# First MLP layer of a spectral block: input divided as 128 and 64 rows instead of 96 and 96, with DMAs that change partitions; x1's statistics, the squares and two orders moved

## The chip, the cores and the metric

The kernel runs on all 8 cores of one Trainium2 chip, one launch. The metric is the device time in microseconds of the slowest core: before the change a median of 832.99 over three runs (832.05 to 833.27).

## The reference, cut to what matters

Sixteen images of 32 by 32 pixels and 384 channels pass two residual blocks. The first is the one that the change touches:

```python
h = einsum('bhwc,cm->bhwm', groupnorm(x), w_pw1)         # 384 -> 768 channels
h = star_scale * maximum(h, 0) ** 2 + star_bias
f = rfft2(h)                                             # 32 x 17 frequencies
f = f.reshape(B, H, 17, 8, 96)                           # 8 blocks of 96 channels
o1r = relu(xr @ w1[0] - xi @ w1[1] + b1[0])              # first MLP layer, complex
o1i = relu(xi @ w1[0] + xr @ w1[1] + b1[1])
o2  = softshrink(complex (o1r + i o1i) @ w2 + b2)        # second MLP layer
x1  = x + (irfft2(o2) + h) @ w_pw2                       # 768 -> 384 channels
```

The second block takes statistics of x1, gates four small 3x3 convolutions and adds the result. Its convolution part runs for two images per core.

## The kernel before, in words

Each core works through six images in turn (four for the gates, then two of its own), called image 0 to image 5 below. For one image:

- `pw1`: 16 products with w_pw1 (each 9 matmuls of 384 columns). ScalarE applies the relu, GpSimd squares (`square`), VectorE adds and subtracts rows in pairs (`fold_rows`).
- `transform`: 12 groups of the discrete Fourier transform, T0 to T11, four f32 matmuls of 136 columns each. The first six stand between the `pw1` products, T6 to T11 in pairs inside units 1, 2 and 3 of the MLP. A group's result leaves PSUM by a ScalarE copy (`fold_copy`) and two VectorE operations (`fold`, L1136 and L1138); the next group waits for the second one (`fold_sb`), as all share two PSUM banks. VectorE then finishes the even groups into `spec` (`fold_even`), GpSimd the odd ones (`fold_odd`).
- `spec` holds per block of 96 channels (a slot) the real and the imaginary part side by side in 96 partitions. Six slots are finished in place with 128 channels, and `move_spectrum`, a DMA of the SP queue, takes the upper 32 partitions to the two remaining slots.
- The MLP runs in 8 units u = 0 to 7: two blocks by one half of the frequencies (288 columns in even units, 256 in odd ones). A unit's first layer has 192 inputs (96 real, 96 imaginary) and 192 outputs per block. `layer1_x` gives 128 outputs of one block, in one of two banks (6 and 7), and `layer1_y` the last 64 outputs of both blocks, side by side, in the bank that `layer1_x` of the first block has used; it waits until ScalarE's relu has emptied that (`mid_sb`). Between the two calls of `layer1_x` and `layer1_y` stands an odd transform group in units 1 to 3 only. ScalarE writes relu and its upper part (`hidden`), GpSimd the rest (`mid_lo`). The second layer of unit u is run in unit u+1 (`layer2_x`, `layer2_y`), its soft shrinkage on VectorE in unit u+2 (`shrunk`, L1161 and L1165).
- After unit 7 come two frequency groups of the product with w_pw2 (`pw2_first`, 9 matmuls each) that fill the time until the last second layer, and then the others. They read `mix_lo`, which GpSimd makes after `mid_lo` of unit 7.
- Queues: each engine and SP keep the order in which the code issues. The order is written by hand in each engine's `iteration`. In image 0, SP loads w_pw2 after all of `pw1` and before the first `move_spectrum`.

In image 1 and later VectorE also takes the statistics of the previous image's x1 (`bn_x1`, six operations of L1203, and `aggregate`), one before and five after the last `fold_rows`, ahead of the fold of T6.

f32 matmuls show in the trace as two records each. The lines to keep in mind: L619 transform, L639 `layer1_x`, L649 `layer1_y`, L669 to L671 and L682 second layer, L702 to L704 w_pw2.

Of the kernel before, what the change touches and what calls it, by code (L numbers as in the profile page):

```python
# [6 lines left out]
F32 = mybir.dt.float32  # L7
# [6 lines left out]
P = 128  # L14
# [162 lines left out]
def build(nc, x, w_pw1, star, mlp1_in, mlp2_in, w_pw2, c1w, c1b, clw, clb, c2, gate_w, gate_b, tables, stencils, out, at):  # L177
    with ExitStack() as ctx:
# [20 lines left out]
        w1 = sb("w1", [BS, NB, 3, BS])  # L199
        w1_of = [w1[:, :, 1 - r:3 - r].rearrange("p k a o -> p k (a o)") for r in range(2)]  # L200
# [26 lines left out]
        mix_hi = nc.alloc_sbuf_tensor_at("mix_hi", [P, 2 * HT, WF, 2, H], F32R, offset=mix_at)  # L227
        mid_hi = [nc.alloc_sbuf_tensor_at(f"mid_hi_{late}", [P, 2, 3, HALF], F32R, offset=mix_at + late * HT * MIX_TILE * 4)
# [94 lines left out]
        pw1_ps, relu_sb, square_sb = sem("pw1_ps"), sem("relu_sb"), sem("square_sb")  # L323
# [9 lines left out]
        spec_moved = [[sem(f"spec_moved_{m}_{j}") for j in range(HT)] for m in range(2)]  # L333
        pieces_moved = [sem(f"pieces_moved_{half}") for half in range(2)]
# [18 lines left out]
        NCONST = 5 + 4 + 4 * len(PAIRS) + 2 + 2 * len(PAIRS) + 2 + 4  # L353
# [108 lines left out]

        block = ctx.enter_context(nc.Block())
# [15 lines left out]
        def _(sp):  # L479
# [10 lines left out]
            sp.dma_start(w1_of[0], mlp1_in[0:BS].rearrange("p k a o -> p k (a o)")).then_inc(const_in, 16)  # L490
# [34 lines left out]

            def move_last(b, m):
# [7 lines left out]
            for b in range(NI):  # L534
# [34 lines left out]
        def _(pe):  # L569
# [54 lines left out]
            def layer1_x(b, u, i):  # L624
# [5 lines left out]
                if kb % HB == HT:  # L630
                    for moved in spec_moved[kb // HB]:
                        pe.wait_ge(moved, 16 * (b + 1))
# [4 lines left out]
                o = l1_bank[c % 2][:, 0:hi - lo]  # L637
                for r in range(2):
                    t = mm(o, w1_of[r][:, kb, 0:P], spec[:, slot(kb), r, lo:hi], start=(r == 0), stop=(r == 1))  # L639
                t.then_inc(l1_ps, 1)  # L640

            def layer1_y(b, u):
# [4 lines left out]
                for r in range(2):  # L647
# [1050 lines left out]
```

## Time and profile before

| | |
|---|---|
| median of 3 runs | 832.99 us |
| profiled execution, its own time | 830.21 us |
| its span on the cores | 825.6 to 828.1 us |
| busy share TensorE / VectorE / GpSimd / ScalarE | 93 / 72 / 47 / 37 % |
| TensorE's granted clock, mean | 0.993 |

The span is what the trace covers; the time has 2.1 us around it. Times inside the trace are counted from the span's start, on the slowest core, core 2. A steady image takes some 124 us; the steady-state rows are those of image 2, whose MLP begins at 317.42 us. A "slot" below is the time that one record of a f32 matmul takes the array.

### The profile page before, as it was taken

The page shows a single profiled execution, that of the slowest core. Times are in us where ns is not written, and L with a number is a line of the kernel's source. Part 1 is how long each engine was busy: PE and PEld are TensorE (multiplying, and loading weights), DVE is VectorE, ACT ScalarE, POOL GpSimd, SP SyncE. Part 2 cuts the span into 40 slices and gives each one's busy share as a digit, 9 for nine tenths or more (in the row PEclk, how much of TensorE's full clock was granted, in tenths as well). Part 3 has the DMA queues.
Part 4 walks back from the last instruction along what each step waited for, and adds up shares of the span by engine and source line. Part 5 has one row for each costly group of instructions (what it writes and reads, how often), then busy time and mean ns, then how long its engine had stood idle before and what let it go on. Part 6 is the DMA issues. An engine that isn't in the chain of part 4 may idle for free.

```text
span 827.9 us, 13332 instructions; the slowest of 8 cores (825.6 to 828.1 us)
## 1 busy us (share of the span) xinstructions
PE 767.1 (93%) x4846; PEld 651.1 (79%) x4846; DVE 595.5 (72%) x1419; ACT 308.7 (37%) x629; POOL 391.6 (47%) x552
## 2 busy tenths in 40 slices
PE   1979899999999999999999999999999999999986
PEld 1967669897779897779897779897778898777953
DVE  5678867468977468977468977468977578975455
ACT  2345441424451424451424451424451424453112
POOL 1448646156546156546156546156546156646000
PEclk9999999999999999999999999999999999999989
DMA  9512100420300430300420300420300420030004
GB/s 238 96 33 75 34 2 21 154 83 15 98 21 21 153 84 15 97 21 21 154 83 14 98 22 21 158 79 14 98 21 21 153 77 21 21 98 21 8 1 152
DMA packets 31667, 54.15 MB, mean 65 GB/s; under 512 B 9812, under 2 KB 21268, under 8 KB 31476
## 3 DMA queue, kind: packets, MB, share of 16 engines
q1 hardware_dynamic: 31604, 53.31, 22.1%
q8 instruction: 39, 0.64, 0.3%
q14 instruction: 24, 0.20, 0.1%
HBM read 32.25 MB, written 11.01 MB: 52 GB/s over the span
## 4 chain that ended last, share of the span: by engine, by line
PE 63%; DVE 17%; issue 6%; POOL 6%; DMA 3%; ACT 3%; SPq 1%; DVEq 0%; POOLq 0%; ACTq 0%
PE bank L619 6%; PE bank L639 5%; PE bank L702 5%; PE bank L704 5%; PE bank L703 5%; PE bank L649 4%; PE bank L590 4%; PE bank L592 4%; PE bank L591 4%; PE bank L682 4%; POOL mix_lo L1598 4%; PE bank L751 3%; PE bank L791 3%; PE bank L669 2%; DVE stat L1203 2%
## 5 line engine op out<-in xcount | busy, mean ns | idle before, releaser
L1576 POOL TENSOR_TENSOR hid<-hid 128x384 f32<-128x384 f32 x96 | 89.7, 938 | 193.8 <-ACT hid L968 193.8
L1591 POOL TENSOR_TENSOR mid_lo<-mid,mid_hi 128x288 fp32r<-128x288 f32 (+1 forms) x144 | 111.5, 780 | 131.3 <-ACT mid_hi L1000 128.6
L702 PE MATMUL bank<-w_pw_hi,mix_hi 128*128 128x384 f32 x288 | 100.2, 348 | 7.0 <-POOL mix_lo L1598 7.0
L1598 POOL TENSOR_TENSOR mix_lo<-mix_soft,mix_hi 128x512 fp32r<-128x512 f32 x72 | 90.5, 1293 | 30.3 <-ACT mix_hi L1011 30.3
L619 PE MATMUL bank<-tab,hid 128*128 128x136 f32 x576 | 82.2, 285 | 18.4 <-DVE mix L1138 15.4
L639 PE MATMUL bank<-spec,w 96*128 96x288 f32 (+1 forms) x384 | 98.4, 399 | 0.0
L704 PE MATMUL bank<-w_pw_hi,mix_lo 128*128 128x384 f32 x288 | 96.8, 336 | 0.0
L703 PE MATMUL bank<-w_pw_lo,mix_hi 128*128 128x384 f32 x288 | 96.8, 336 | 0.0
L619 PEld LDWEIGHTS bank<-tab,hid 128*128 128x128 f32 x576 | 72.1, 190 | 31.0 <-issue 21.3
L590 PE MATMUL bank<-w_pw_hi,xn_hi 128*128 128x384 f32 x264 | 93.2, 353 | 0.0
L592 PE MATMUL bank<-w_pw_hi,xn_lo 128*128 128x384 f32 x264 | 88.7, 336 | 0.0
L591 PE MATMUL bank<-w_pw_lo,xn_hi 128*128 128x384 f32 x264 | 88.6, 336 | 0.0
L968 ACT ACTIVATE hid<-bank 128x384 f32<-128x384 f32 x96 | 47.1, 491 | 101.8 <-PE bank L592 95.1
L1126 DVE TENSOR_TENSOR hid<-hid 128x384 f32<-128x384 f32 x48 | 35.3, 736 | 64.9 <-POOL hid L1576 64.4
L639 PEld LDWEIGHTS bank<-spec,w 96*128 96x128 f32 x384 | 69.4, 189 | 15.7 <-issue 4.4
L998 ACT ACTIVATE mid<-bank,bias1x 128x288 f32<-128x288 f32 (+1 forms) x96 | 46.8, 488 | 82.3 <-PE bank L639 82.3
L1165 DVE SCALAR_TENSOR_TENSOR mix_soft<-bank,below_at,mix_soft 96x288 f32<-96x288 f32 (+1 forms) x144 | 71.6, 497 | 5.1
L1161 DVE SCALAR_TENSOR_TENSOR mix_soft<-bank,bias,spec 96x288 f32<-96x288 f32 (+1 forms) x144 | 70.4, 489 | 3.2 <-PE bank L682 3.2
L985 ACT ACTIVATE mix<-bank 128x272 f32<-128x272 f32 x72 | 28.7, 398 | 101.7 <-PE bank L619 101.6
L702 PEld LDWEIGHTS bank<-w_pw_hi,mix_hi 128*128 128x128 f32 x288 | 54.1, 188 | 12.8 <-POOL mix_lo L1598 8.1
L1000 ACT ACTIVATE mid_hi<-mid 128x288 fp32r<-128x288 f32 (+1 forms) x144 | 62.0, 431 | 4.6
L669 PE MATMUL bank<-mid_hi,w2x_hi 128*96 128x288 f32 (+1 forms) x192 | 59.3, 309 | 3.9 <-POOL mid_lo L1591 1.6
(181 smaller groups left out, 1632.6 us busy)
## 6 DMA issues: line engine op xcount, KB each, us to landing
xin<-in_x SPq DMA_DIRECT2D x33, 512.0 KB, 6.7
by_row<-mix SPq DMA_DIRECT2D x40, 192.0 KB, 5.3
spec<-by_row SPq DMA_DIRECT2D x40, 192.0 KB, 3.9
spec<-spec SPq DMA_DIRECT2D x36, 136.0 KB, 2.3
mix_soft<-spec SPq DMA_DIRECT2D x36, 72.0 KB, 2.0
mix_soft<-spec SPq DMA_DIRECT2D x36, 64.0 KB, 2.0
x_last<-in_x SPq DMA_DIRECT2D x3, 512.0 KB, 6.9
out<-xin SPq DMA_DIRECT2D x6, 256.0 KB, 2.2
```

The lines of the kernel that those rows point to most:

```text
L590: mm(o, hi, w_pw1_hi[:, k, cols], start=(k == 0), stop=False)
L591: mm(o, hi, w_pw1_lo[:, k, cols], start=False, stop=False)
L592: i = mm(o, xn_lo[:, k, t], w_pw1_hi[:, k, cols], start=False, stop=(k == KC - 1))
L619: i = mm(col_bank[t // 2][:, t % 2 * 2 * NFOLD:(t % 2 + 1) * 2 * NFOLD], hid_m[m][:, 2 * t + 1 - parity, j * P:(j + 1) * P], fold_table_sb ...
L639: t = mm(o, w1_of[r][:, kb, 0:P], spec[:, slot(kb), r, lo:hi], start=(r == 0), stop=(r == 1))
L669: mm(o, w2x_hi[:, kb, cols], upper, start=True, stop=False)
L702: mm(o, hi, w_pw2_hi[:, k, :], start=(k == 0), stop=False)
L703: mm(o, hi, w_pw2_lo[:, k, :], start=False, stop=False)
L704: t = mm(o, lo, w_pw2_hi[:, k, :], start=False, stop=(k == 2 * HT - 1))
L1576: g.tensor_tensor(r, r, r, ALU.mult).then_inc(square_sb, 1)
L1591: g.tensor_tensor(mid_lo[at_], mid[at_], mid_hi[u // 4][at_], ALU.subtract).then_inc(mid_lo_sb, 1)
L1598: g.tensor_tensor(kept_of(mix_lo[tile], half), kept_of(mix_soft[tile], half), kept_of(mix_hi[:, tile], half), ALU.subtract).then_inc(mix_s ...
```

## The change

The 192 inputs of a block are divided as 128 and 64. A slot of `spec` gets the first 32 imaginary channels in partitions 96 to 127 (`move_part`), and the last 64 imaginary channels of two blocks lie side by side in the 128 partitions of a new tensor `rest` (`move_rest`). `layer1_x` is then one matmul of 128 rows per block, and `layer1_rest` adds two of 64 rows, one per block, in different banks; `layer1_y` is two matmuls of 128 rows and two of 64, all in one bank. The weights come as `w1x` and `w1y` in 18 more small DMAs. Besides: the square of one relu tile per image (and four more in image 0) goes from GpSimd to ScalarE; x1's statistics are spread over units 0 and 1; in unit 3 the fold of T10 goes ahead of a soft shrinkage; the two first w_pw2 groups go through the three input tiles alternately (`pw2_two`), and one of GpSimd's `mixed_lo` goes ahead of unit 7's `hidden_lo`.

```diff
+            def move_rest(b, kb):
+                p, i = pair_of(kb)
+                if p == 2:
+                    sp.wait_ge(l1_ps, 3 * UNITS * b + 6)
+                sp.dma_start(rest[p][i * YB:(i + 1) * YB, :], spec_sb_all[P - BS:BS, slot(kb), 1, :]).then_inc(rest_moved[p], 16)
+            def move_part(b, kb):
+                m, j = divmod(kb, HB)
+                for moved in spec_moved[m] if j == HT else spec_moved[m][j:j + 1]:
+                    sp.wait_ge(moved, 16 * (b + 1))
+                sp.dma_start(spec_sb_all[BS:P, slot(kb), 0, :], spec_sb_all[0:P - BS, slot(kb), 1, :]).then_inc(part_moved[kb], 16)
...
-                for tile in range(HT + 1):
-                    move_spectrum(b, tile)
-                if more and b > 0:
-                    sp.wait_ge(bn2, 2 * KC * b)
-                    load(b + 1, xin, x_front)
-                for tile in range(HT + 1, 2 * HT):
-                    move_spectrum(b, tile)
+                for m in range(2):
+                    if m == 1 and more and b > 0:
+                        sp.wait_ge(bn2, 2 * KC * b)
+                        load(b + 1, xin, x_front)
+                    for j in range(HT):
+                        move_spectrum(b, HT * m + j)
+                        move_rest(b, HB * m + j)
+                        move_part(b, HB * m + j)
+                    move_part(b, HB * m + HT)
+                    move_rest(b, HB * m + HT)
...
-                for r in range(2):
-                    t = mm(o, w1_of[r][:, kb, 0:P], spec[:, slot(kb), r, lo:hi], start=(r == 0), stop=(r == 1))
-                t.then_inc(l1_ps, 1)
+                mm(l1_bank[c % 2][:, 0:hi - lo], w1x[:, kb, 0:P], spec_sb_all[:, slot(kb), 0, lo:hi], start=True, stop=False)
+
+            def layer1_rest(b, u):
+                lo, hi = SPLIT[u % 2]
+                pe.wait_ge(rest_moved[u // 2], 16 * 2 * (b + 1))
+                for i in range(2):
+                    rows_ = slice(i * YB, (i + 1) * YB)
+                    mm(l1_bank[(3 * u + i) % 2][:, 0:hi - lo], w1y[rows_, u // 2, 0:P], rest[u // 2][rows_, lo:hi],
+                       start=False, stop=True).then_inc(l1_ps, 1)
...
-                for r in range(2):
-                    for i, kb in enumerate(PAIRS[u // 2]):
-                        t = mm(l1_bank[c % 2][i * YB:(i + 1) * YB, 0:hi - lo], w1_of[r][:, kb, P:2 * BS], spec[:, slot(kb), r, lo:hi],
-                               start=(r == 0), stop=(r == 1))
+                for i, kb in enumerate(PAIRS[u // 2]):
+                    mm(l1_bank[c % 2][i * YB:(i + 1) * YB, 0:hi - lo], w1x[:, kb, P:2 * BS], spec_sb_all[:, slot(kb), 0, lo:hi],
+                       start=True, stop=False)
+                for i in range(2):
+                    rows_ = slice(i * YB, (i + 1) * YB)
+                    t = mm(l1_bank[c % 2][rows_, 0:hi - lo], w1y[rows_, u // 2, P:2 * BS], rest[u // 2][rows_, lo:hi],
+                           start=False, stop=True)
                 t.then_inc(l1_ps, 1)
...
+            def pw2_two(b):
+                pe.wait_ge(mid_sb, 3 * UNITS * (b + 1))
+                if b == 0:
+                    pe.wait_ge(w_pw2_sb, 2 * HT)
+                for k in range(HT):
+                    for i in FIRST_ORDER[0:2]:
+                        pw2_part(b, i, k)
...
+                if on_scalar(b, n):
+                    act.wait_ge(relu_sb, 2 * NT * b + n + 1)
+                    fn(hid_m[m][:, t, :], hid_m[m][:, t, :], ACT.Square).then_inc(square_act_sb, 1)
...
+                    for group in group_of(u, 0) if u == 3 else ():
+                        fold(b, *group)
                     if u >= 2:
                         shrunk(b, 4 * (u - 2))
...
+                    if u == 7:
+                        mixed_lo(b, 3, slice(0, 1))
                     hidden_lo(b, u)
...
                     if u == 7:
-                        mixed_lo(b, 3)
+                        mixed_lo(b, 3, slice(1, HT))
                         mixed_lo(b, 2)
```

`on_scalar(b, n)` is true for the last of the 16 relu tiles, and in image 0 for tiles 1, 3, 5 and 7 too.

TensorE, unit 0 of image 0, before (L639 `layer1_x`, L649 `layer1_y`, L619 the transform group that opens unit 1):

```order
L639 MATMUL bank6<-spec,w1 128x288 [waits spec_sb_even,spec_sb_odd,setup_act,const_in]
L639 MATMUL bank6<-spec,w1 128x288
L639 MATMUL bank7<-spec,w1 128x288 [waits spec_sb_odd,spec_sb_even]
L639 MATMUL bank7<-spec,w1 128x288
L649 MATMUL bank6<-spec,w1 64x288 [waits mid_sb]
L649 MATMUL bank6<-spec,w1 64x288 x3
L619 MATMUL bank4<-tab,hid1 128x136 [waits fold_sb,hid_ready]
```

The same place in the changed kernel (L672 `layer1_x`, L680 `layer1_rest`, L689 and L693 `layer1_y`, L656 the transform):

```order
L672 MATMUL bank6<-spec,w1x 128x288 [waits spec_sb_odd,spec_sb_even,part_moved_0,setup_act,const_in]
L672 MATMUL bank7<-spec,w1x 128x288 [waits part_moved_1,spec_sb_odd,spec_sb_even]
L680 MATMUL bank6<-rest_0_51,w1y 128x288 [waits rest_moved_0]
L680 MATMUL bank7<-rest_0_51,w1y 128x288
L689 MATMUL bank6<-spec,w1x 64x288 [waits mid_sb]
L689 MATMUL bank6<-spec,w1x 64x288
L693 MATMUL bank6<-rest_0_51,w1y 64x288 x2
L656 MATMUL bank4<-tab,hid1 128x136 [waits fold_sb,hid_ready]
```

Bank 6 was complete before the second block's matmuls began; now it is complete with `layer1_rest`, behind them, and the matmuls that wait for its relu come next.

SP's queue in image 0, before, from the load of w_pw2 (L540) on (L523 `move_spectrum`):

```order
L540 DMA xn_place_67<-in_w_pw2 128x2304 [waits pw1_ps]
L523 DMA spec<-spec 32x1088 [waits spec_sb_odd,spec_sb_even] x6
L531 DMA mix_soft_0_59<-spec 32x576 [waits soft_sb]
```

And now (L574 the load, L540 `move_spectrum`, L551 `move_rest`, L558 `move_part`):

```order
L574 DMA xn_place_71<-in_w_pw2 128x2304 [waits pw1_ps]
L540 DMA spec<-spec 32x1088 [waits spec_sb_odd,spec_sb_even]
L551 DMA rest_0_51<-spec 64x544
L558 DMA spec<-spec 32x544 [waits spec_moved_0_0]
L540 DMA spec<-spec 32x1088 [waits spec_sb_odd,spec_sb_even]
L551 DMA rest_0_51<-spec 64x544
L558 DMA spec<-spec 32x544 [waits spec_moved_0_1]
```

Each `move_part` waits on the queue until the `move_spectrum` two places ahead has landed, and the next tile's DMAs stand behind it.

VectorE around the last `fold_rows` of image 1 (L1126, L1128), before: the statistics of x1 (L1203, L1217) and the fold of T6 (L1136, L1138).

```order
L1203 BN_STATS stat<-xin 128x6 [waits x1_ready]
L1126 TENSOR_TENSOR hid1<-hid1 128x384 [waits square_sb]
L1128 SCALAR_TENSOR_TENSOR hid1<-hid1 128x384 [waits sum_sb]
L1203 BN_STATS stat<-xin 128x6 [waits x1_ready] x5
L1217 BN_AGGR mv<-stat 128x2 [waits bn2]
L1217 BN_AGGR mv<-stat 128x2 x2
L1136 TENSOR_TENSOR mix<-bank4,mix 128x272 [waits copy_sb]
L1138 TENSOR_TENSOR mix<-bank4,mix 128x272 [waits fold_step]
```

The same place now (L1257 statistics, L1180 and L1182 `fold_rows`, L1190 and L1192 the folds of T6 and then T7):

```order
L1257 BN_STATS stat<-xin 128x6 [waits x1_ready] x2
L1180 TENSOR_TENSOR hid1<-hid1 128x384 [waits square_act_sb,square_sb]
L1182 SCALAR_TENSOR_TENSOR hid1<-hid1 128x384 [waits sum_sb]
L1257 BN_STATS stat<-xin 128x6 [waits x1_ready]
L1190 TENSOR_TENSOR mix<-bank4,mix 128x272 [waits copy_sb]
L1192 TENSOR_TENSOR mix<-bank4,mix 128x272 [waits fold_step]
L1257 BN_STATS stat<-xin 128x6 [waits x1_ready] x2
L1190 TENSOR_TENSOR mix<-bank4,mix 128x272 [waits copy_sb]
L1192 TENSOR_TENSOR mix<-bank4,mix 128x272 [waits fold_step]
```

One statistic instead of five and an aggregate stands between `fold_rows` and the fold of T6; the last statistic and the aggregate follow T7's `fold_even`.

## Rows read from the trace of the kernel before

**Rows 1.** The page, part 1: busy time, share of the span and instructions.

```profile
PE 767.1 (93%) x4846; PEld 651.1 (79%) x4846; DVE 595.5 (72%) x1419; ACT 308.7 (37%) x629; POOL 391.6 (47%) x552
```

**Rows 2.** TensorE's waits, whole span: us in total, times, longest.

```profile
PE bank L619 <- DVE mix L1138: 15.4, 15, 1.8
```

**Rows 3.** Timeline of TensorE, image 2: start, us, instruction, count [idle before].

```profile
320.79 1.19 PE L619 MATMUL bank<-tab,hid 128*128 128x136 f32 x8
325.03 1.17 PE L619 MATMUL bank<-tab,hid 128*128 128x136 f32 x8 [1.31 <-DVE mix L1138]
...
329.87 1.19 PE L619 MATMUL bank<-tab,hid 128*128 128x136 f32 x8
330.90 2.10 PE L639 MATMUL bank<-spec,w 96*128 96x288 f32 x8
332.84 1.09 PE L619 MATMUL bank<-tab,hid 128*128 128x136 f32 x8
...
340.81 1.16 PE L619 MATMUL bank<-tab,hid 128*128 128x136 f32 x8 [0.44 <-DVE mix L1138]
...
345.64 2.21 PE L639 MATMUL bank<-spec,w 96*128 96x288 f32 x8
347.78 1.19 PE L649 MATMUL bank<-spec,w 96*64 96x288 f32 x8
348.90 0.36 PE L669 MATMUL bank<-mid_hi,w2x_hi 128*96 128x256 f32 x1
...
351.00 0.33 PE L669 MATMUL bank<-mid_hi,w2x_hi 128*96 128x256 f32 x1 [0.41 <-POOL mid_lo L1591]
```

**Rows 4.** Timeline of ScalarE, unit 4 of image 2.

```profile
346.92 0.50 ACT L998 ACTIVATE mid<-bank,bias1x 128x288 f32<-128x288 f32 x1 [2.96 <-PE bank L639]
```

**Rows 5.** Timeline of VectorE, units 0 to 2 of image 2.

```profile
320.66 3.05 DVE L1203 BATCH_NORM_STATS2 stat<-xin 128x6 f32<-128x512 f32 x5
...
324.44 0.44 DVE L1138 TENSOR_TENSOR mix<-bank,mix 128x272 f32<-128x272 f32 x1
...
332.06 0.44 DVE L1138 TENSOR_TENSOR mix<-bank,mix 128x272 f32<-128x272 f32 x1
```

**Rows 6.** Busy time per engine, units 2 to 4 of image 2.

```profile
331.60:350.80 19.20, 18.38 (x127) 13.65 (x125) 18.60 (x44) 9.46 (x21) 11.26 (x21) 1.00 0.34 105
```

**Rows 7.** Timelines of TensorE and GpSimd after unit 7, image 2.

```profile
370.17 0.41 PE L702 MATMUL bank<-w_pw_hi,mix_hi 128*128 128x384 f32 x1 [0.46 <-POOL mix_lo L1598]
...
373.19 0.34 PE L702 MATMUL bank<-w_pw_hi,mix_hi 128*128 128x384 f32 x1
...
374.75 0.28 PE L669 MATMUL bank<-mid_hi,w2x_hi 128*96 128x256 f32 x1
...
368.75 7.50 POOL L1598 TENSOR_TENSOR mix_lo<-mix_soft,mix_hi 128x512 fp32r<-128x512 f32 x6
```

**Rows 8.** Timeline of TensorE, image 0.

```profile
41.37 1.19 PE L619 MATMUL bank<-tab,hid 128*128 128x136 f32 x8 [1.84 <-DVE hid L1128]
...
60.03 2.11 PE L639 MATMUL bank<-spec,w 96*128 96x288 f32 x8
...
63.19 1.19 PE L619 MATMUL bank<-tab,hid 128*128 128x136 f32 x8
...
67.57 1.17 PE L619 MATMUL bank<-tab,hid 128*128 128x136 f32 x8 [1.46 <-DVE mix L1138]
```

**Rows 9.** SP, image 0; DMA issues to 60 us, then 300 to 350 us.

```profile
57.76 16.52 SPq L523 DMA_DIRECT2D spec<-spec  x4
...
spec<-spec SPq DMA_DIRECT2D x1, 136.0 KB, 5.9
...
spec<-spec SPq DMA_DIRECT2D x6, 136.0 KB, 2.3
```

**Rows 10.** Busy time and granted clock, two stretches near the end (columns as Rows 6).

```profile
796.00:800.00 4.00, 1.04 (x8) 0.77 (x6) 2.09 (x10) 0.68 (x1) 0.55 (x1) 0.83 0.00 0
800.90:805.10 4.20, 4.20 (x6) 1.48 (x7) 1.44 (x3) 0.00 (x0) 0.00 (x0) 0.50 0.00 0
```

The columns of Rows 6 and 10 are: stretch, its length, busy time (and instructions) of TensorE's matmuls, its weight loads, VectorE, ScalarE and GpSimd, then the granted clock, the DMA share and GB/s.

More of the change, by code:

```diff
@@ L227, in build @@
         mix_hi = nc.alloc_sbuf_tensor_at("mix_hi", [P, 2 * HT, WF, 2, H], F32R, offset=mix_at)
+        REST = 2 * 3 * HALF
+        rest = [nc.alloc_sbuf_tensor_at(f"rest_{p}", [P, NF], F32, offset=o)
+                for p, o in enumerate((mix_at + REST * 4, mix_at + (REST + NF) * 4, mix_at + REST * 4, hid0_at + 2 * MIX_TILE * 4))]
         mid_hi = [nc.alloc_sbuf_tensor_at(f"mid_hi_{late}", [P, 2, 3, HALF], F32R, offset=mix_at + late * HT * MIX_TILE * 4)
@@ L333, in build @@
         spec_moved = [[sem(f"spec_moved_{m}_{j}") for j in range(HT)] for m in range(2)]
+        part_moved, rest_moved = [sem(f"part_moved_{kb}") for kb in range(NB)], [sem(f"rest_moved_{p}") for p in range(len(PAIRS))]
         pieces_moved = [sem(f"pieces_moved_{half}") for half in range(2)]
@@ L461, in build, with on_scalar, squared_by @@
         OUTPUTS = [(j, k, half) for j in range(OWN) for half in range(2) for k in range(KC)]
+        def on_scalar(b, n):
+            return n == 2 * NT - 1 or b == 0 and n < NT and n % 2 == 1
+        def squared_by(scalar, b, n):
+            per_image = [sum(on_scalar(a, t) == scalar for t in range(2 * NT)) for a in range(b)]
+            return sum(per_image) + sum(on_scalar(b, t) == scalar for t in range(n + 1))
         block = ctx.enter_context(nc.Block())
@@ L629, in layer1_x @@
                     pe.wait_ge(done, 2 * HT * b + tile_of(kb) + 1)
-                if kb % HB == HT:
-                    for moved in spec_moved[kb // HB]:
-                        pe.wait_ge(moved, 16 * (b + 1))
+                pe.wait_ge(part_moved[kb], 16 * (b + 1))
                 if c >= 2:
@@ L898, in iteration @@
                         layer1_x(b, u, 1)
+                        layer1_rest(b, u)
                     for group in group_of(u, 1):
@@ L902, in iteration @@
                         layer1_y(b, u)
-                    for j in range(2) if last else ():
-                        pw2_first(b, j)
+                    if last:
+                        pw2_two(b)
                     for i in range(4) if u > 0 else ():
@@ L1430, in iteration @@
                         fold_rows(b, n)
-                    if tail and n == 2 * NT - 2:
-                        bn_x1(b - 1, 0)
+                    for i in range(2) if tail and n == 2 * NT - 2 else ():
+                        bn_x1(b - 1, i)
                 for u in range(UNITS + 1):
@@ L1443, in iteration @@
                         own_bias(own, small_bank)
-                    for group in group_of(u, 0):
+                    for group in group_of(u, 0) if u != 3 else ():
                         fold(b, *group)
@@ L1454, in iteration @@
                             fold_rows(b, 2 * NT - 1)
-                            bn_x1(b - 1, 1)
-                            for n in range(2, 2 * KC):
-                                bn_x1(b - 1, n)
-                            aggregate(b - 1, bn2, mv2)
+                            bn_x1(b - 1, 2)
+                        if u == 1:
+                            bn_x1(b - 1, 3)
+                            bn_x1(b - 1, 4)
                     elif u == 0:
@@ L1591, in hidden_lo, with mixed_lo @@
                     g.tensor_tensor(mid_lo[at_], mid[at_], mid_hi[u // 4][at_], ALU.subtract).then_inc(mid_lo_sb, 1)
-            def mixed_lo(b, v):
+            def mixed_lo(b, v, some=slice(0, HT)):
                 before = HT * {3: 0, 2: 1, UNITS - 2: 2, UNITS - 1: 3}[v]
-                for n, (tile, half) in enumerate(splits_of(v)):
+                for n, (tile, half) in list(enumerate(splits_of(v)))[some]:
                     pool.wait_ge(mix_hi_sb, SPLITS * b + before + n + 1)
```

41 lines of the change are left out of this document (24 added, 17 removed).

## The prediction

> **What bounds the kernel now.** I read the page first: TensorE is busy for 93% of the span [rows 1], so nearly every slot that it does without would be time, if what it waits for keeps up. Next its list of waits: apart from the start and the tail, the transform group behind VectorE's fold is the largest, 15.4 us in 15 waits [rows 2]. Then the timeline of one steady image, to see where in the units these waits stand [rows 3], and the busy time of the stretch behind them: from unit 2 to the end of unit 4 VectorE is busy 18.60 of 19.20 us [rows 6]. In that stretch VectorE, not TensorE, sets the pace; the wait before the last second-layer product of unit 4 (0.41 us at 351.00) ends 0.15 us after a soft shrinkage, as the transform at 325.03 starts 0.15 us after its fold's end at 324.88 [rows 3, 5].
>
> **What a slot and a change of shape cost.** Eight records of `layer1_x` between two transforms take 332.84 - 330.90 = 1.94 us, so a slot is 0.243 us at 288 columns [rows 3]. In unit 4, between row-tiled second-layer products and column-tiled `layer1_y`, the same eight take 2.14: 0.20 more. `layer1_y` has eight records in pairs, so four slots (0.97), and takes 1.12: 0.15 more. So an excursion into another tile shape costs about 0.14 us, entry and start. In the Trainium skill, "TensorEngine Tiling (Array Packing)", section Key Properties, a change of tiling mode drains the array; the trace agrees, with these 0.14 us.
>
> **The change in a unit without a transform inside (0, 4, 5, 6, 7).** Before: 348.90 - 345.64 = 3.26 us from `layer1_x` to the second layer [rows 3]. Now `layer1_x` has 4 slots and `layer1_rest` 2 (its two matmuls lie in different rows and banks, as those of L682, which run in pairs): 2 slots or 0.49 us less, and one excursion more. But both banks are complete only at the end of `layer1_rest`, and `layer1_y` waits for the relu of the first. Start of unit + 0.10 + 0.97 + 0.14 + 0.49 = 1.70 when the rest ends. ScalarE's relu began at 346.92 [rows 4], 0.21 after the fourth slot's end (345.64 + 0.10 + 0.97 = 346.71), so now at +1.91; it takes 0.50, and 0.1 passes to TensorE: `layer1_y` starts at +2.51, where before it started at +2.14. It then costs 1.12, plus one more excursion (0.14), since it passes from 128 rows by 64 columns to 64 by 64. The second layer starts at +3.77: 0.51 us later than before. In the shorter half likewise. What is behind the wait on TensorE is the whole second layer. The saved slots are thus lost here; the relu had been hidden by the second block's matmuls.
>
> **Units 1 to 3 (images 1 to 5).** Unit 0 ends 0.4 later (0.51, less about 0.1 that T6 gains as its last rows are squared earlier, on ScalarE; my estimate). T7 started 325.03 - 320.79 = 4.24 us after T6, behind five statistics (3.05 us) [rows 3, 5]. With these spread it waits only for T6's own chain: 332.06 + 0.44 - 329.87 = 2.63, plus 0.15, so 2.78 [rows 3, 5]. T7 comes 4.24 - 2.78 - 0.4 = 1.06 earlier. Behind it VectorE sets the pace, its work is the same, and its chain starts with the fold of T8: after T7 the excursion more in `layer1_y` takes 0.14, so it starts 0.91 earlier. In unit 3 the fold of T10 is put first, which takes the 0.44 at 340.81 away from TensorE [rows 3], but not work from VectorE: it idles 0.27 until ScalarE's copy of T10 is there, and ends unit 4's shrinkages 0.91 - 0.27 = 0.65 to 0.7 earlier. I take **-0.70** at the end of unit 4. The slots that units 1 to 4 save show as waits for VectorE. If VectorE were not the bound, unit 4 would end 1.0 to 1.5 earlier.
>
> **Units 5 to 7:** 3 x 0.51 = **+1.54**. VectorE has slack again there.
>
> **The two w_pw2 groups.** From 370.17 less its wait of 0.46 to 374.75 are 5.04 us for 18 matmuls [rows 7]; the last nine take 374.75 - 373.19 = 1.56, so 0.173 each, and 18 with one entry 3.2. The waits are for `mix_lo`, which GpSimd makes one in 7.50/6 = 1.25 us while TensorE used one per 0.52. One `mix_lo` is now ready early, and each serves two groups (1.04 us): the second is due 1.04 after the first product and made by then. **-1.84**.
>
> Sum for each of images 1 to 4: -0.70 + 1.54 - 1.84 = -1.0, together **-4.0**. In image 5 the waits before the two groups are shorter (0.45 us for `mix_lo`), so -0.70 + 1.54 - about 0.9 = **0**.
>
> **Image 0.** The four squares on ScalarE take most of the 1.84 at 41.37 away [rows 8], and I take 1.9 earlier for the start of unit 0: 58.15 instead of 60.03, and SP's load of w_pw2 and its first `move_spectrum` from 57.76 to 55.9 too. That DMA lands 5.9 us after issue, since it lies behind the load [rows 9]: 61.8. Only then is `move_part` of the first block issued, and only after that, at about 62.4, the spectrum of the second block, which lands 2.3 later [rows 9] at 64.7, and then its part, by the same 2.3 (it has half the bytes, and may take less) at 67.0. Before, `layer1_x` waited for none of these. Unit 0's second block starts at 67.0, its rest 0.6 later, and with the relu's path and `layer1_y` (0.1 + 0.5 + 0.2 + 0.5 + 0.1, then 1.26) T6 comes at 70.3 instead of 63.19. T7, which waited for VectorE, comes at 70.3 + 2.78 = 73.1 instead of 67.57: **+5.5** [rows 8]. TensorE has then idled some 6 us. Where it was busy 1.04 of 4 us before 800, the granted clock after it was 0.50 (its level of 1.2 GHz) for 4.2 us [rows 10]. Half the clock after 67.0 adds nothing, if it doesn't fall, up to 2.1 (the array's work until T6, doubled); I take 1.5, as this idle time is the longer one. Units 5 to 7 and the w_pw2 groups give -0.3. Image 0: **+6.7**.
>
> **Sum:** -4.0 + 0 + 6.7 = +2.7 on the profiled execution's 830.21. It stands 2.8 under the median of the runs, so I predict 832.99 + 2.7 = **835.7**. The 18 more weight DMAs queue on SP during `pw1` of image 0, which hides them; the first `move_spectrum` was issued at 57.76 [rows 9], long behind them. Were they late for the first MLP unit, they would add to image 0's wait for its parts nothing, since that is longer.
>
> **Rivals.** A change within 0.2% (1.7 us) can't be told from none.
>
> 1. *VectorE isn't the bound in units 2 to 4*, because its operations shrink when GpSimd's work lies elsewhere. Then the gain of T7 and the 0.44 stay and slots count: 0.8 to 1.5 more per image over five, and half of the excursions' price, 827 to 831: faster. For it: many of its folds differ by a factor of two in length. Against it: 18.60 of 19.20 busy. It decides if unit 4 ends more than 1.2 us earlier. Chance 0.20.
> 2. *The added changes of shape cost nothing* between tiled shapes: 0.14 x 4 units and some of the others, 3 to 4 us in all: 831.5 to 832.5, no change. No row shows a step from one tiled shape to another. Chance 0.15.
> 3. *Image 0's DMAs cost less*, as the load doesn't hold them: 4 less, 831: faster. Rows 9 speak against it. Chance 0.10.
> 4. *`layer1_y`'s two 64 by 64 products don't run side by side*, as they are in different rows but one bank. L682's pair writes two banks; no row shows one bank. Two slots more in each unit, 0.46 x (4 units and some of 1 to 3) x 6 = 11 to 15: 847 to 850. In the same page of the Trainium skill, section Gotcha 1: PSUM Pressure, different row tiles can't use one bank at once; by it this rival would hold. The same goes for a `move_part` that lands late in every image. Chance 0.12.
> 5. My forecast, 833 to 838: 0.43.
>
> **Range and chances.** 829 to 842 leaves out most of rival 4 and the far end of rival 1. The forecast's own range is 833 to 838. Faster by over 0.2%: rival 1, rival 3: with a little of the others 0.32. Same: rival 2 and the lower end of the forecast, 0.23. Slower 0.45.
>
> **What would show it.** Right: `layer1_y` in units 0, 4, 5, 6, 7 waits for ScalarE's relu, some 0.6 us; T7 stands 2.8 after T6; no wait in the w_pw2 groups; in image 0 a wait of 5 us or more for `part_moved`. Wrong: records of L693 that start one after another; unit 4 of image 2 without a wait for VectorE; image 0's MLP starting on time.

## The result

The changed kernel takes 835.61 us (median of 5 runs, 835.04 to 836.24) against 832.65 us (5 runs of the kernel before on the same chip): ratio 1.0038, 95% interval 1.0024 to 1.0053, so about 3 us slower. Its profiled execution has cores of 828.2 to 833.6 us, mean 831.0; those of before 825.6 to 828.1, mean 827.2. Some executions of a kernel fall into a slower state of the chip, whatever the kernel; the times and ratios in this document leave them out.

**Where the time went, by image.** Starts of stages are read from the timelines of TensorE on all eight cores; the median core is given, in us from the span's start.

| start of | before | after | shift |
|---|---|---|---|
| image 0, unit 0 | 60.27 | 64.94 | +4.7 |
| image 0, unit 1 | 64.46 | 75.23 | +10.8 |
| image 1 | 156.70 | 165.25 | +8.6 |
| image 2 | 281.25 | 288.59 | +7.3 |
| image 3 | 405.70 | 412.36 | +6.7 |
| image 4 | 529.97 | 535.58 | +5.6 |
| image 5 | 655.45 | 659.72 | +4.3 |
| last conv2 group | 821.53 | 826.50 | +5.0 |

Image 0 loses 8.6, images 1 to 4 win back 4.3, image 5 and the tail lose 0.7 up to the last matmul. The two traces are 5 us apart where the medians are 3 apart: the profiled execution of the kernel before took 830.21 us, 2.4 under its median, and that of the changed kernel 835.61, which is its median.

The page has the answer to [rows 1]: TensorE's busy time hasn't fallen, though two of the eight slots that `layer1_x` took in each unit are gone.

```profile
PE 767.4 (92%) x4846; PEld 626.6 (75%) x4846; DVE 593.9 (71%) x1419; ACT 307.7 (37%) x640; POOL 384.5 (46%) x542
```

The list of TensorE's waits (us in total, times, longest) answers to [rows 2]. The wait behind VectorE's fold fell from 15.4 us in 15 to 4.4 in 4; two new waits stand above it, one for ScalarE's relu and one for the moves (of its 9.5 us, 8.3 are in image 0).

```profile
PE bank L689 <- ACT mid L1050: 17.2, 30, 0.6
...
PE bank L672 <- DMA spec<-spec: 9.5, 4, 6.7
...
PE bank L656 <- DVE mix L1192: 4.4, 4, 2.4
...
PE bank L713 <- DVE mix_soft L1219: 2.3, 6, 0.4
```

Next the timeline of TensorE in image 3, which no transfer disturbs on this core: T6 and T7, the start of unit 2 and of its second layer, unit 4, and the two w_pw2 groups (for [rows 3] and [rows 7]).

```profile
454.36 1.19 PE L656 MATMUL bank<-tab,hid 128*128 128x136 f32 x8
...
457.14 1.16 PE L656 MATMUL bank<-tab,hid 128*128 128x136 f32 x8
...
463.15 1.13 PE L672 MATMUL bank<-spec,w1x 128*128 128x288 f32 x4
...
467.36 0.36 PE L713 MATMUL bank<-mid_hi,w2x_hi 128*96 128x256 f32 x1
...
477.74 1.24 PE L672 MATMUL bank<-spec,w1x 128*128 128x288 f32 x4
478.90 0.76 PE L680 MATMUL bank<-rest,w1y 64*128 64x288 f32 x4
480.25 0.70 PE L689 MATMUL bank<-spec,w1x 128*64 128x288 f32 x4 [0.58 <-ACT mid L1050]
480.88 0.70 PE L693 MATMUL bank<-rest,w1y 64*64 64x288 f32 x4
481.51 0.36 PE L713 MATMUL bank<-mid_hi,w2x_hi 128*96 128x256 f32 x1
...
483.20 0.33 PE L713 MATMUL bank<-mid_hi,w2x_hi 128*96 128x256 f32 x1 [0.38 <-DVE mix_soft L1219]
...
503.46 0.44 PE L746 MATMUL bank<-w_pw_hi,mix_hi 128*128 128x384 f32 x1
...
506.68 0.28 PE L713 MATMUL bank<-mid_hi,w2x_hi 128*96 128x256 f32 x1
```

In the kernel before, the second layer of unit 2 (image 2) begins here:

```profile
334.98 0.36 PE L669 MATMUL bank<-mid_hi,w2x_hi 128*96 128x256 f32 x1
```

ScalarE's timeline for the relu of unit 4 (for [rows 4]), and the busy time of units 2 to 4 (for [rows 6], same columns):

```profile
479.69 0.50 ACT L1050 ACTIVATE mid<-bank,bias1x 128x288 f32<-128x288 f32 x1 [3.78 <-PE bank L680]
```

```profile
463.85:483.00 19.15, 18.27 (x127) 11.87 (x125) 18.30 (x45) 8.97 (x21) 10.81 (x21) 1.00 0.49 138
```

The reader is to see: T7 stands 2.78 us after T6; `layer1_x` to the second layer takes 481.51 - 477.74 = 3.77 where it took 3.26; the idle time lies in front of `layer1_y`, released by the relu; the two w_pw2 groups take 3.22 without a wait. In unit 2, where a transform stands before `layer1_y`, neither kernel has a listed wait (idle time is listed from 0.15 us on), and from the unit's start to its second layer the changed one takes 467.36 - 463.15 = 4.21 for 334.98 - 330.90 = 4.08: the two slots saved (0.49) are gone, and 0.62 has come in changes of shape.

Image 0 (for [rows 8]), then SP's timeline there and how long the moves issued from 50 to 60 us took to land (for [rows 9]), and the granted clock:

```profile
57.67 1.17 PE L656 MATMUL bank<-tab,hid 128*128 128x136 f32 x8 [2.44 <-DVE mix L1192]
65.56 1.30 PE L672 MATMUL bank<-spec,w1x 128*128 128x288 f32 x2 [6.73 <-DMA spec<-spec]
68.48 1.30 PE L672 MATMUL bank<-spec,w1x 128*128 128x288 f32 x2 [1.61 <-DMA spec<-spec]
...
71.63 1.23 PE L689 MATMUL bank<-spec,w1x 128*64 128x288 f32 x4 [0.59 <-ACT mid L1050]
...
73.94 2.18 PE L656 MATMUL bank<-tab,hid 128*128 128x136 f32 x8
75.91 1.24 PE L672 MATMUL bank<-spec,w1x 128*128 128x256 f32 x4
...
77.72 0.96 PE L656 MATMUL bank<-tab,hid 128*128 128x136 f32 x6
```

```profile
55.27 0.33 SPq L574 DMA_DIRECT2D xn_place<-in_w_pw  x1
56.13 0.57 SPq L540 DMA_DIRECT2D spec<-spec  x1
...
63.42 0.55 SPq L558 DMA_DIRECT2D spec<-spec  x1
64.08 0.53 SPq L540 DMA_DIRECT2D spec<-spec  x1
...
66.42 0.51 SPq L558 DMA_DIRECT2D spec<-spec  x1
```

```profile
spec<-spec SPq DMA_DIRECT2D x1, 136.0 KB, 7.3
```

```profile
59.30:76.30 17.00, 8.53 (x25) 4.41 (x26) 5.79 (x12) 2.80 (x7) 7.54 (x10) 0.50 0.40 111
```

Both blocks wait, the first until its part lands, the second for a chain of two moves behind it; from then on the records of the first layer and T6 take about twice as long, at a granted clock of 0.50 (1.2 GHz). It is at 0.50 from 59.3 to 76.3 us on this core, so it fell when the wait of 6.73 us, which begins at 58.8, had just begun, behind two earlier waits for VectorE (0.55 and 2.44 us).

The second of those is 0.7 us longer than in the kernel before, where T5, the last transform ahead of unit 0, waits 1.75 us. T5 waits for the fold of T4, and that for ScalarE's copy of T4. Ahead of this copy ScalarE changes the sign of some of the first layer's weights: in one instruction before (L1049), in two now (L1101, L1102), as the weights lie in two tensors. The added one takes 0.52 us; that it makes most of the longer wait is read from the order of the trace, and no run takes it away alone. TensorE and ScalarE before, then ScalarE now:

```profile
59.03 1.17 PE L619 MATMUL bank<-tab,hid 128*128 128x136 f32 x8 [1.75 <-DVE mix L1138]
```

```profile
52.78 0.84 ACT L1049 ACTIVATE w<-w 96x768 f32<-96x768 f32 x1
```

```profile
50.85 0.85 ACT L1101 ACTIVATE w1x<-w1x 32x768 f32<-32x768 f32 x1
51.73 0.52 ACT L1102 ACTIVATE w1y<-w1y 128x384 f32<-128x384 f32 x1
```

### The profile page after: what moved, and what is told of

The parts are those of the page before. It is cut to its first block, busy times and chain, and to the rows that moved or that the text cites. A ratio compares the mean times of both kernels' runs of the same rounds, so it can differ in the third digit from the quotient of the medians.

```text
span 833.6 us, 13552 instructions; the slowest of 8 cores (828.2 to 833.6 us)
## 1 busy us (share of the span) xinstructions
PE 767.4 (92%) x4846; PEld 626.6 (75%) x4846; DVE 593.9 (71%) x1419; ACT 307.7 (37%) x640; POOL 384.5 (46%) x542
## 4 chain that ended last, share of the span: by engine, by line
PE 69%; DVE 13%; issue 6%; DMA 5%; ACT 3%; POOL 2%; SPq 1%; DVEq 0%; POOLq 0%; ACTq 0%
PE bank L656 7%; PE bank L746 5%; PE bank L748 5%; PE bank L747 5%; PE bank L726 4%; PE bank L672 4%; PE bank L627 4%; PE bank L629 4%; PE bank L628 3%; PE bank L799 3%; PE bank L680 3%; PE bank L713 3%; PE bank L689 3%; PE bank L839 3%; PE bank L693 3%
## 5 line engine op out<-in xcount | busy, mean ns | idle before, releaser
L1637 POOL TENSOR_TENSOR hid<-hid 128x384 f32<-128x384 f32 x86 | 79.4, 923 | 193.1 <-ACT hid L1017 193.1
L656 PE MATMUL bank<-tab,hid 128*128 128x136 f32 x576 | 83.5, 288 | 6.0 <-DVE mix L1192 4.4
L656 PEld LDWEIGHTS bank<-tab,hid 128*128 128x128 f32 x576 | 72.5, 192 | 19.9 <-issue 16.3
L1180 DVE TENSOR_TENSOR hid<-hid 128x384 f32<-128x384 f32 x48 | 32.0, 667 | 64.0 <-POOL hid L1637 57.7
L672 PE MATMUL bank<-spec,w1x 128*128 128x288 f32 (+1 forms) x192 | 57.1, 416 | 9.5 <-DMA spec<-spec 9.5
L1190 DVE TENSOR_TENSOR mix<-bank,mix 128x272 f32<-128x272 f32 x72 | 31.3, 434 | 43.4 <-ACT mix L1037 43.3
L713 PE MATMUL bank<-mid_hi,w2x_hi 128*96 128x288 f32 (+1 forms) x192 | 59.3, 309 | 2.7 <-DVE mix_soft L1219 2.3
L1063 ACT ACTIVATE mix_hi<-mix_soft 128x512 fp32r<-128x512 f32 x72 | 40.0, 618 | 46.7 <-DVE mix_soft L1233 45.7
```

The costliest lines, as they stand in the source:

```text
L656: i = mm(col_bank[t // 2][:, t % 2 * 2 * NFOLD:(t % 2 + 1) * 2 * NFOLD], hid_m[m][:, 2 * t + 1 - parity, j * P:(j + 1) * P], fold_table_sb ...
L672: mm(l1_bank[c % 2][:, 0:hi - lo], w1x[:, kb, 0:P], spec_sb_all[:, slot(kb), 0, lo:hi], start=True, stop=False)
L713: mm(o, w2x_hi[:, kb, cols], upper, start=True, stop=False)
L1637: g.tensor_tensor(r, r, r, ALU.mult).then_inc(square_sb, 1)
```

## The experiments

All ratios are to the kernel before, measured on the same chip. Times an image are the median core's start of image 5 less its start of image 1, divided by 4.

| kernel | us | ratio (95%) | image 1 starts | an image |
|---|---|---|---|---|
| before | 832.7 to 833.6 | 1 | 156.7 | 124.7 |
| after | 835.61 | 1.0038 (1.0024 to 1.0053) | 165.3 | 123.6 |
| pw2_only | 822.12 | 0.9866 (0.9845 to 0.9886) | 154.5 | 122.8 |
| stats_only | 821.28 | 0.9857 (0.9834 to 0.9880) | 153.4 | 123.4 |
| squares_only | 827.18 | 0.9933 (0.9917 to 0.9949) | 153.5 | 124.3 |
| division_only | 854.46 | 1.0254 (1.0234 to 1.0274) | 171.0 | 126.3 |
| no_division | 810.26 | 0.9727 (0.9707 to 0.9748) | 150.7 | 121.3 |
| load_later | 833.25 | 0.9999 (0.9988 to 1.0011) | 161.2 | 123.8 |
| moves_batched | 832.13 | 0.9975 (0.9949 to 1.0000) | 161.5 | 123.7 |
| rest_first | 822.83 | 0.9874 (0.9860 to 0.9888) | 162.8 | 121.4 |
| interleaved | 830.24 | 0.9962 (0.9948 to 0.9975) | 165.0 | 122.4 |
| combined | 818.34 | 0.9824 (0.9806 to 0.9843) | 157.4 | 121.4 |
| rest_split | 848.57 | 1.0190 (1.0168 to 1.0212) | 166.7 | 125.8 |

**One part at a time.** The first three keep the kernel before and take one part each.

pw2_only:

```diff
+            def pw2_two(b):
...
+                for k in range(HT):
+                    for i in FIRST_ORDER[0:2]:
+                        pw2_part(b, i, k)
...
+                        mixed_lo(b, 3, slice(1, HT))
```

> The kernel before, with one part of the change alone: the first two w_pw2 groups of an image taken tile by tile (pw2_two), one mix_lo made ahead of the last unit's mid_lo, and the column transforms waiting for only as many w_pw2 results as they read. My theory (the term of the forecast): the 18 matmuls take 3.2 us instead of 5.04, -1.84 us in images 0 to 4 and -0.9 in image 5, so -8 to -10 us: 823 to 825. Rival: what follows the two groups (the second-layer products of the last unit, conv1, the third group) waits for ScalarE's relu, GpSimd or VectorE instead and takes most of it back: 829 to 832. Telling: L669's and the third group's waits behind the two.

The run has the changed wait of the column transforms too. Measured: -1.34%, 11.2 us, a bit over the high end. Images 1 to 4 gain 1.9 each (124.7 to 122.8). Of the rival nothing shows.

stats_only has the hunks on `bn_x1`, on the fold of unit 3 and on `on_scalar`, and squares_only the last of these alone (in image 0 it takes four more squares, tiles 1, 3, 5 and 7, not three):

```diff
+                if on_scalar(b, n):
+                    act.wait_ge(relu_sb, 2 * NT * b + n + 1)
+                    fn(hid_m[m][:, t, :], hid_m[m][:, t, :], ACT.Square).then_inc(square_act_sb, 1)
```

> The kernel before, with x1's statistics spread over units 0 and 1, the fold of T10 put ahead of the shrinkage in unit 3, and the squares of one row tile an image (and three more in image 0) on ScalarE; no division, no change of the w_pw2 groups. My theory: T7 comes 2.78 us after T6 instead of 4.24, VectorE then sets the pace to the end of unit 4, which comes 1.46 - 0.27 = 1.2 us earlier: -6 us for five images, and -1.9 for image 0's squares: 824 to 826. Rival 1 of the prediction (VectorE isn't the bound in units 2 to 4): also the 0.44 us of unit 3 counts, unit 4 ends 1.5 to 1.9 earlier, 821 to 823. Second rival: the work of VectorE is the same, so the wait only moves to units 1 to 3 and nothing is gained beyond image 0: 830 to 832.

> The kernel before with the squares of the last row tile of each image, and of three more in image 0, on ScalarE instead of GpSimd, and nothing else of the change. My theory (the forecast's term for image 0): the transforms of image 0 no longer wait for GpSimd's squares, unit 0 starts 1.9 to 2.7 us earlier; in the other images 0.1 for T6, which VectorE's five statistics take back: 829.5 to 831. Rival: it has no part in it (0), and image 0's gain in the kernel with the statistics spread came from their spread: 832 to 833.

Measured: -11.9 us and -5.6 us, both more than I expected. The squares bring image 1's start forward by 3.2 us (I had 1.9 to 2.7) and take 0.4 us off each of images 1 to 4, since T6 and the transforms behind it come earlier; the spread statistics and the fold in front add 0.9 an image. The time of stats_only lies in the range of rival 1, but that alone doesn't decide, as the squares gave more than either had. From unit 0 to unit 5 of image 3 it takes 33.59 us where the kernel before takes 35.07, 1.48 less, and squares_only has 0.48 of that (34.59). What decides is the start of unit 3 to that of unit 5: 13.84 in stats_only, 14.02 in squares_only. "VectorE is the bound" had this stretch 0.27 longer, rival 1 had it 0.44 shorter; it is 0.18 shorter, between the two.

division_only has the hunks on `w1x`, `rest`, the moves and the first layer:

```diff
-                    t = mm(o, w1_of[r][:, kb, 0:P], spec[:, slot(kb), r, lo:hi], start=(r == 0), stop=(r == 1))
+                mm(l1_bank[c % 2][:, 0:hi - lo], w1x[:, kb, 0:P], spec_sb_all[:, slot(kb), 0, lo:hi], start=True, stop=False)
+            def layer1_rest(b, u):
```

> The kernel before, with the first MLP layer's division into 128 and 64 rows alone, its DMAs and its weights. My theory: unit 0 and units 5 to 7 of each image cost 0.51 us more each, units 1 to 4 hide theirs behind VectorE: +2.05 in each of six images, +12; image 0 starts its MLP some 9 us late behind the load of w_pw2; DMA waits of a us or two in all: +20 to +24, 853 to 857. The record of the changed kernel alone (835.6) would say the division costs +3 only if the other two parts gave nothing. Rival: the other two parts gave little, and this kernel shows 836 to 842. Second rival: only image 0 costs, and the relu's waits stand where TensorE had waited anyway: 840 to 844.

> The changed kernel without the division: the first MLP layer as before, with the w_pw2 groups and the statistics of the changed kernel. My theory: the two gains lie in different stretches and add up: 832.6 - 9 - 8 = 815 to 818. Rival: they overlap, as the one ends where VectorE's shrinkages end, and the sum is the larger of the two: 822 to 825. The difference between this kernel and the changed one (835.6) is the price of the division with the rest in place: 18 to 20 us by my theory, 11 to 13 by the rival.

Measured: the division alone costs 2.54%, 21.2 us, as expected: 14.3 in image 0 and 1.6 in each of images 1 to 4. The other two parts alone give -11.2 - 11.9 = -23.1, and together, as no_division, -22.7: they add up, and the rival that they overlap is out. no_division is 5 us below the range that I expected, as both parts gave more than I had put. With them in place the division costs 1.0038 - 0.9727 = 3.1%, 25.9 us (I had 18 to 20), of which 165.3 - 150.7 = 14.6 in image 0, and an image costs 2.3 more instead of 1.6. It is dearer there because in the kernel before T7's wait behind five statistics covered most of unit 0's delay: from unit 0 to unit 5 of image 3 the division adds 0.02 us to the kernel before and 0.68 to no_division. TensorE's list of waits in no_division has no line for a relu of the first layer:

```profile
PE bank L628 <- DVE mix L1155: 5.1, 5, 1.7
...
PE bank L678 <- DVE mix_soft L1182: 2.7, 7, 0.4
```

**Image 0.** load_later and moves_batched change SP's order in the changed kernel.

```diff
-                    sp.wait_ge(pw1_ps, 2 * NT)
-                    sp.dma_start(w_pw2_in, w_pw2).then_inc(w_pw2_loaded, 16)
...
                         move_part(b, HB * m + j)
+                        if (b, m, j) == (0, 0, 1):
+                            sp.wait_ge(pw1_ps, 2 * NT)
+                            sp.dma_start(w_pw2_in, w_pw2).then_inc(w_pw2_loaded, 16)
```

> The changed kernel with one edit: SP's load of w_pw2 in image 0 is issued behind the moves of the first two blocks, not ahead of the first. My theory: image 0's wait comes from that load, as its part of the first block, and SP's queue behind it, waited for a move that landed behind the load. The first move then lands some 2 us after issue, not 7, and the second block's layer1_x starts some 4 to 5 us earlier (64 instead of 68.5), with less of the half clock behind it: 829 to 831.5, -4 to -6 us. The chain of four moves, each waiting for the last, stays. Rival: the moves take as long by themselves (small packets), and the second block starts within 1.5 us of where it does: 834 to 836.

In moves_batched the load stands after tile 2's part, and tiles 0 and 1 are moved thus:

```diff
+                    for j in range(2):
+                        move_spectrum(b, HT * m + j)
+                        move_rest(b, HB * m + j)
+                    for j in range(2):
+                        move_part(b, HB * m + j)
```

> The changed kernel with the load of w_pw2 behind all of the first half's tile moves, and SP's order changed in every image: the spectrum and the rest of tiles 0 and 1, then the parts of both, so that the second block's spectrum no longer stands behind the first block's part. My theory: image 0's second block starts at about 60.5 to 62, 7 to 8 us earlier than 68.5; with the clock 8 to 10 us in all: 825.5 to 828. In steady images the first parts land later, but tile 1 is done some us ahead of the first unit, which hides it; a wait of layer1_x there would show as 0.3 to 1 us per image and leave 829 to 832 (the rival).

Measured: -3.2 us and -5.2 us against the changed kernel (0.39% and 0.63%); both short of the expectation, and their intervals overlap. By the traces they are the same: image 1 starts at 161.2 and 161.5, and an image takes what it takes in the changed kernel, within 0.2 us. TensorE's timeline in load_later shows the first block at its time and the second 4.2 us earlier than 68.48:

```profile
59.19 1.16 PE L673 MATMUL bank<-spec,w1x 128*128 128x288 f32 x2
64.29 1.30 PE L673 MATMUL bank<-spec,w1x 128*128 128x288 f32 x2 [3.94 <-DMA spec<-spec]
```

So the load is the cause of 4 us of the wait, and the rival is out: the first move no longer stands behind the load, neither on SP's queue nor on its way. What stays is seen in moves_batched, in SP's timeline, TensorE's, and the granted clock behind:

```profile
59.29 0.54 SPq L540 DMA_DIRECT2D spec<-spec  x1
59.88 0.59 SPq L551 DMA_DIRECT2D rest<-spec  x1
60.51 1.65 SPq L558 DMA_DIRECT2D spec<-spec  x2
```

```profile
57.47 2.05 PE L661 MATMUL bank<-tab,hid 128*128 128x136 f32 x8 [2.43 <-DVE mix L1197]
62.75 2.27 PE L677 MATMUL bank<-spec,w1x 128*128 128x288 f32 x4 [3.23 <-DMA spec<-spec]
```

```profile
57.60:71.20 13.60, 9.79 (x33) 5.73 (x34) 7.38 (x17) 3.12 (x7) 9.05 (x14) 0.50 0.23 56
```

Tile 1's spectrum is complete at 59.3 only, and two moves in a row stand behind it. ScalarE's second instruction for the weights (0.5 us) stands ahead of the fold that tile 1 needs, here too.

The clock is at half with the shortened wait as well, and here it fell at 57.6, before TensorE waited for any move: T5 already takes 2.05 us where it takes 1.17 in the changed kernel. So the wait for the moves isn't shown to be what makes the clock fall. The kernels that keep the old first layer have a granted clock of 1.00 up to the end of unit 0 on every core, and T5 waits 1.75 us in them instead of 2.4; no run has the shorter wait before T5 together with the moves, so what lowers the clock stays open. In both kernels unit 0 takes 4.28 us from `layer1_y` to unit 1, as in the changed kernel; in image 3, at full clock, it is 2.30.

**The relu.** rest_first and interleaved leave the DMAs and change TensorE's order.

```diff
-                        layer1_x(b, u, 0)
-                        layer1_x(b, u, 1)
                         layer1_rest(b, u)
+                        layer1_x(b, u, 0)
+                        layer1_x(b, u, 1)
```

> The changed kernel with layer1_rest ahead of the two layer1_x in every unit: it opens both banks, and each block's 128-row matmul closes its own, so that ScalarE's relu of the first block runs beside the second block's matmul, as before the change. Same matmuls, same number of them. My theory: the relu (0.5 us and its paths), bared by layer1_rest, is what cost the saved slots. First bank complete at start + 1.1 instead of 1.7, layer1_y at + 1.9 instead of 2.5: 0.6 us less in unit 0 and units 5 to 7, also one change of shape less there; unit 4's is hidden by VectorE. 2.4 us in each of six images, -12 to -16: 819.5 to 823.5. Rival: ScalarE would be late anyway (its queue holds mid_hi and the folds' copies), or the changes of shape make up the 0.5 us: then 831 to 835.

```diff
+                    if 5 <= u < UNITS:
+                        layer2_x(b, u - 1, 0)
                     if not last:
                         layer1_y(b, u)
```

> The changed kernel with the first of the previous unit's second-layer products (3 matmuls, 0.73 us) put between layer1_rest and layer1_y in units 5, 6 and 7, so that TensorE has work while ScalarE makes the relu. It adds one change of shape a unit. My theory: 0.6 us of wait goes, 0.1 to 0.15 comes for the change of shape, so -0.45 x 3 x 6 = -8: 826.5 to 829. Rival: layer1_y's own relu comes later and the next unit's first layer1_x, which needs its bank, or the second layer, which waits for mid_lo, waits instead: 833 to 837.

Measured: rest_first -13.6 us against the changed kernel (1.64%), as expected, and interleaved -6.3 (0.76%), where I had -8. Unit 4 of image 3 in rest_first, TensorE and ScalarE:

```profile
470.75 0.65 PE L681 MATMUL bank<-rest,w1y 64*128 64x288 f32 x4
471.33 1.24 PE L668 MATMUL bank<-spec,w1x 128*128 128x288 f32 x4
472.68 0.71 PE L690 MATMUL bank<-spec,w1x 128*64 128x288 f32 x4
```

```profile
472.12 0.50 ACT L1051 ACTIVATE mid<-bank,bias1x 128x288 f32<-128x288 f32 x1 [3.10 <-PE bank L668]
```

The relu begins 1.37 us into the unit instead of 1.95, beside the second block's matmul, and `layer1_y` 1.93 after the start instead of 2.51. An image takes 2.2 us less. The idle time before `layer1_y` is 472.68 - (471.33 + 1.24) = 0.11 where it was 0.58; the other 0.1 of the gain is one change of shape less. This shows the relu's wait to be what cost the units without a transform. Unit 4 doesn't get shorter by it (7.0 us in both): TensorE waits for VectorE at its end instead. In interleaved unit 5 gains 0.40 (5.92 for 6.32 us): the wait's 0.56 less a change of shape.

rest_split adds work of two known kinds:

```diff
-                        layer1_rest(b, u)
+                        layer1_rest(b, u, (0,))
...
+                        layer1_rest(b, u, (1,))
```

> The changed kernel with layer1_rest split: layer1_x(0), its rest, layer1_x(1), its rest. The two rest matmuls no longer run side by side (one slot pair more, 0.49 us at 288 columns), and there is one change of shape more each unit (0.14); the first relu starts 0.5 us earlier. My theory: in units 0, 5, 6, 7 the relu's wait (0.6) is filled by this added work, layer1_y starts at start + 2.45 instead of + 2.51: no change. In units 1 to 3 the added 0.63 us stands ahead of a transform; VectorE, whose order has that transform's fold next, idles for part of it: 0 to 0.6 us per unit, 0 to 1.8 per image. 834 to 843, most likely 838. If VectorE didn't bound units 1 to 4 at all, 0.63 in each of four units: 850. If changes of shape were free and an unpaired rest cost nothing: 824 to 828.

Measured: 1.5% over the changed kernel, 848.57 us, far above the likeliest 838 and near the 850 of "VectorE doesn't bound". Unit 4 of image 3 (TensorE, 288 columns) and the busy time of that image's units 2 to 4:

```profile
485.28 0.75 PE L672 MATMUL bank<-spec,w1x 128*128 128x288 f32 x2
485.97 0.75 PE L680 MATMUL bank<-rest,w1y 64*128 64x288 f32 x2
486.65 0.75 PE L672 MATMUL bank<-spec,w1x 128*128 128x288 f32 x2
487.33 0.75 PE L680 MATMUL bank<-rest,w1y 64*128 64x288 f32 x2
488.01 0.71 PE L689 MATMUL bank<-spec,w1x 128*64 128x288 f32 x4
```

```profile
470.20:490.70 20.50, 20.45 (x128) 12.73 (x128) 17.07 (x44) 9.53 (x21) 10.57 (x21) 1.00 0.40 123
```

Two things were wrong in that expectation. Each two slots (0.49) take 0.68, so a change between full and half rows costs 0.20 each way, not 0.14 there and back. And units 1 to 3 grew by 0.67, 0.80 and 0.53 us. Unit 4 is 0.1 shorter although its first layer has 0.2 more work: the wait for a shrinkage at its end, 0.38 in the changed kernel, is gone. So VectorE covered 0.4 us, and no more.

**combined** is rest_first with moves_batched.

> The changed kernel with both cures: layer1_rest ahead of layer1_x in each unit, and the moves batched with the load of w_pw2 behind them. My theory: they act in different places and add up: 1.0038 - 0.0164 - 0.0063 = 0.981 of the kernel before, 816 to 818.5. It stays behind the changed kernel without the division (0.973), as units 1 to 4 are VectorE's and image 0 still waits for two moves in a row behind tile 1. Rival: image 0's earlier start is lost, as in the changed kernel some of it was: 820 to 823.

Measured: 818.34 us, as expected; the two cures add up. It stays 8 us behind no_division, which is the fastest of all and beats both kernels. An image takes 121.4 in combined and 121.3 in no_division: even with the relu covered, the two slots saved in each unit (0.49 us) are paid out, in changes of shape and the rest of the relu's wait, and at the end of unit 4 in waits for VectorE (0.8 us for 0.7). Image 0 still costs 157.4 - 150.7 = 6.7 us.

## Why the prediction came out as it did

It forecast +2.7 us, and the median time rose 3.0. That is closer than its terms were, by luck twice over. Two errors cancelled: by its terms the two small parts were worth about -18 and the division about +21; they measured -22.7 and +25.9. And in the traces, whose stages the terms add up, the shift is +5.0 up to the last matmul and not +2.7: image 0 is 1.9 dearer than forecast, image 5 with the tail 0.7, images 1 to 4 gain 0.3 more.

- **Units without a transform, +0.51 each: right,** to 0.01. `layer1_y` starts at +2.51 and the second layer at +3.77, as worked out; the wait is 0.6 us in five units of each of six images. rest_first shows its cause.
- **T7 2.78 after T6: right,** 457.14 - 454.36.
- **End of unit 4, -0.70:** measured 34.23 for 35.07 from unit 0, -0.84. **The step that failed is the reason given,** that from unit 2 to the end of unit 4 VectorE sets the pace, and that the slots saved in units 1 to 4 show as waits for VectorE. That holds at the end of unit 4 alone, where rest_split shows cover for 0.4 us. In units 2 and 3 TensorE has no listed wait, and its own work counts: unit 2 takes 4.21 us for 4.08 up to its second layer. There the added changes of shape took 0.62 us, where the prediction's price of 0.14 an excursion makes 0.28; rest_split has 0.20 for each way. In units without a transform the relu's wait hid that error. Of the fold of T10 put in front, the prediction had VectorE lose 0.27; 0.18 was gained. The two engines were nearly even; rival 1 was half true, but its sign, an end of unit 4 more than 1.2 us earlier, did not come. Without the division the stretch takes 33.55, so the division cost 0.68 in it (0.65 by the prediction), and the other parts gave 1.52 instead of 1.3.
- **w_pw2 groups, -1.84: right** in images 0 to 4 (3.22 for the 18 matmuls, -1.9 an image).
- **Images 1 to 4, -1.0 each: right,** -4.3 for the four. Image 5 and the tail, 0: +0.7 on the median core, up to the last matmul.
- **The squares: a term too small.** 1.9 in image 0 and 0.1 beyond, against 3.2 and 0.4 an image. The changed kernel keeps image 0's share: its unit 0 starts at 64.9 where that of division_only starts at 68.0, as the load and the moves are issued that much earlier.
- **Image 0, +6.7: too small by 1.9.** The chain of moves was right, link by link. The first move landed 7.3 us after issue, not 5.9, so the second block started at 68.48, not 67.0. The half clock cost 3.1 us, not 1.5: from the second block to unit 1's start 75.91 - 68.48 = 7.43 at half clock, and 455.39 - 451.09 = 4.30 in image 3 at full clock (unit 0 there starts at 450.47, its second block 0.62 later). My upper end of 2.1 ended at T6, but T6 runs at half clock too. Together that is 3.1; it makes 1.9 in the table as the core shown is 0.7 behind the median one and the rest of image 0 gained a little more than forecast. ScalarE's second instruction for the weights was put at nothing: T5 waits 0.7 us longer behind it, which the wait for the moves hides.
- **The weights' DMAs: right,** no wait of TensorE for them shows.
- **Rival 2** (changes of shape free) is out: 0.20 us each in rest_split. **Rival 3** is out: the load held the moves, by 4 us. **Rival 4** is out: L693's four records take 481.51 - 480.88 = 0.63 us, two slots and a change of shape, so its two products run side by side though they write one bank. The Trainium skill, "TensorEngine Tiling (Array Packing)", section Gotcha 1: PSUM Pressure, says that different row tiles can't use one bank at once; here they do, in the same columns of the bank but in different partitions, and the measurement decides.

## What to carry over

Matmuls saved are time only if what they hid has another cover: before splitting a group, see which engine's work on the first bank ran beside the second bank's matmul, and close the first bank first. Price parts apart: here 23 us of gain from two small parts paid for 26 us of loss from the large one, and the sum looked like nothing. An engine that is busy for 97% of a stretch isn't by that its bound; look at how long TensorE waits for it there (0.4 us in the changed kernel), as that alone is what it can cover.

## What the runs showed that I had not expected

VectorE's busy time is no fixed amount of work: from unit 2 to the end of unit 4 some 44 instructions are busy for 18.60 us in the kernel before, 18.30 (45) in the changed one and 17.07 in rest_split (44). The runs don't show why. And a change between 128 and 64 rows costs TensorE 0.20 us each way, which at two slots a piece is 40% on top.
